# Second-layer inputs rounded by conversion to int8, with a new order on each engine around it

## What was changed

VectorE's multiplication by the factor now writes 8-bit integers into a buffer of two tiles (`sb_h8`), and ScalarE widens them to f16; the constant and the subtraction on VectorE are gone. The order changes too: `v_ffn2` is split into its statistics and its last operation, which are called apart; the fourth tile of a window is finished on VectorE and ScalarE in the next window, and so is its widening; the row that scales the first product (`t_rbc`, `a_rbc`) is made one window ahead, and the first window's quantisation no longer starts inside the second. The quantised first-layer inputs have one buffer (`sb_xq`) in place of two, which is filled when the last matmul of the window before has read it.

```diff
@@ -244,8 +245,9 @@
     place[0] = zone2
     sb_hs = at("b_hs", [128, KH * WT], F32, KH * WT * 4)
     sb_x2t = at("b_x2t", [128, 2 * D], F32, 2 * D * 4)
-    sb_xq = at("b_xq", [128, 2 * KD * WX], F16, 2 * KD * WX * 2)
+    sb_xq = at("b_xq", [128, KD * WX], F16, KD * WX * 2)
     sb_abs = at("b_abs", [128, 2 * WT], F32, 2 * WT * 4)
+    sb_h8 = at("b_h8", [128, 2 * KH * 128], I8, 2 * KH * 128)
 
     psum = nc.alloc_psum_tensor("psum", [128, 4096], F32).ap()
     ps = [psum[:, i * 512:(i + 1) * 512] for i in range(8)]
@@ -458,8 +460,6 @@
                                 in_=capd(s_wq, j * 512, [[2 * NCK * 2048, 128], [DH, KD], [1, 512]])).then_inc(*W1LD[j].dma())
         s_xqst(e, 3)
         s_xqst(e, 4)
-        e.wait_ge(*XQST.at(3))
-        s_xqld(e, 1)
         e.wait_ge(*LN_A.at("q", 16))
         for k in range(2):
             e.wait_ge(*X2ST[k].end())
@@ -477,10 +477,10 @@
                 e.wait_ge(*OUT[t % 2].last())
             e.dma_start(out=sb_x2t.ap()[:, (t % 2) * D:(t % 2) * D + D],
                         in_=capd(s_x2, (1 + t * 128) * D, [[D, 128], [1, D]])).then_inc(*X2LD[t % 2].dma(t))
-            if t == 0 or t == 4:
-                w = t // 4
+            if t in (0, 2, 6):
+                w = (t + 2) // 4
                 e.wait_ge(*F_T.at("mm", w, KH - 1))
-                s_xqld(e, w + 2)
+                s_xqld(e, w + 1)
         for t in range(14, 16):
             e.wait_ge(*H_V.at("out", t))
             e.dma_start(out=capd(d_out, t * 128 * D, [[D, 128], [1, D]]),
@@ -529,7 +529,7 @@
                     in_=caps(sb_xqs, 0, [[KD * WT, 128], [WT, KD], [1, n]])).then_inc(*XQST.dma(w))
 
     def s_xqld(e, w):
-        e.dma_start(out=caps(sb_xq, (w % 2) * KD * WX, [[2 * KD * WX, 128], [WX, KD], [1, WX]]),
+        e.dma_start(out=caps(sb_xq, 0, [[KD * WX, 128], [WX, KD], [1, WX]]),
                     in_=capd(s_xq, w * WT, [[TLOC, 128], [128 * TLOC, KD], [1, WX]])).then_inc(*XQLD[w % 2].dma(w))
 
 
@@ -644,11 +644,19 @@
         e.wait_ge(*LN_A.at("xq", 16))
         for w in range(4):
             t_ffn1(e, w)
+
             if w:
                 t_ffn2(e, 4 * w - 2, 0)
-                t_kred(e, w)
-                t_ffn2(e, 4 * w - 2, 1)
-                t_kbc(e, w)
+            t_kred(e, w)
+            if w:
+                for kh in range(16):
+                    t_ffn2_step(e, 4 * w - 2, 1, kh)
+            t_kbc(e, w)
+            if w < 3:
+                t_rbc(e, w + 1)
+            if w:
+                for kh in range(16, KH):
+                    t_ffn2_step(e, 4 * w - 2, 1, kh)
                 for half in range(2):
                     t_ffn2(e, 4 * w - 1, half)
         for t in range(12, 16):
@@ -749,13 +757,9 @@
 
     def t_ffn1(e, w):
         x = sb_xq.ap()
-        if w:
-            e.wait_ge(*F_V.at("ev", w - 1, KH - 1))
-        e.wait_ge(*F_V.at("rc"))
-        t_rbc(e, w)
-        if w == 1:
-            t_kred(e, 0)
-            t_kbc(e, 0)
+        if w == 0:
+            e.wait_ge(*F_V.at("rc"))
+            t_rbc(e, 0)
         e.wait_ge(*XQLD[w % 2].at(w))
         done = 0
         for mh in range(KH):
@@ -770,7 +774,7 @@
                 e.wait_ge(*F_V.at("ev", w, mh - 2))
             for k in range(KD):
                 for half in range(2):
-                    c = (w % 2) * KD * WX + k * WX + half * 257
+                    c = k * WX + half * 257
                     o = b * 512 + 255 + half * 257
                     e.matmul(psum[:, o:o + 257], sb_w1q.ap()[:, k * DH + mh * 128:k * DH + mh * 128 + 128],
                              x[:, c:c + 257], start=k == 0, stop=k == KD - 1).then_inc(*F_T.up("mm", w, mh))
@@ -803,7 +807,7 @@
     def t_ffn2_step(e, t, half, kh):
         w, i = t // 4, t % 4
         if half == 0 and kh == 0:
-            e.wait_ge(*K_V.at("hq", w, i))
+            e.wait_ge(*K_A.at("hq", w, i, 1))
             if t > 1:
                 e.wait_ge(*H_V.at("stt", t - 2))
         if t == 0 and half == 0 and kh % 8 == 0:
@@ -958,7 +962,7 @@
         for w in range(4):
             v_ffn1(e, w)
             v_hquant(e, w)
-        for t in range(12, 16):
+        for t in range(11, 16):
             v_ffn2(e, t)
 
     def v_wscales(e):
@@ -1132,8 +1136,14 @@
 
     def v_ffn1(e, w):
         for g in range(KH + 3):
+            if w > 1 and g == 0:
+                v_ffn2_stats(e, 4 * (w - 2) + 3)
+            if w > 1 and g == 2:
+                v_ffn2_out(e, 4 * (w - 2) + 3)
             if w and g == 22:
-                v_ffn2(e, 4 * (w - 1))
+                v_ffn2_stats(e, 4 * (w - 1))
+            if w and g == 24:
+                v_ffn2_out(e, 4 * (w - 1))
             if g < KH:
                 b = ((w * 33 + g + 1) % 2) * 2
                 e.wait_ge(*F_T.at("mm", w, g))
@@ -1165,6 +1175,8 @@
 
     def v_hquant(e, w):
         am, m, k, i2, r2 = (fcol(w, f) for f in range(5))
+        if w:
+            v_ffn2_stats(e, 4 * (w - 1) + 1)
         e.wait_ge(*K_T.at("red", w))
         e.tensor_reduce(am, ps[kbank(w)].rearrange("p (a b) -> p a b", a=4), axis=AXX, op=ALU.max).then_inc(*K_V.up())
         e.wait_ge(*K_V.last())
@@ -1176,24 +1188,33 @@
         e.tensor_scalar(k, k, 127.0, None, op0=ALU.mult).then_inc(*K_V.up("k", w))
         e.tensor_tensor(r2, i2, i2, op=ALU.mult).then_inc(*K_V.up("r2", w))
         if w:
-            v_ffn2(e, 4 * (w - 1) + 1)
+            v_ffn2_out(e, 4 * (w - 1) + 1)
+
         e.wait_ge(*K_A.at("kbc", w))
         for i in range(4):
+            if i > 1:
+                e.wait_ge(*K_A.at("hq", w, i - 2, 1))
+            elif w:
+                e.wait_ge(*K_A.at("hq", w - 1, i + 2, 1))
             for half in range(2):
-                x = hs_slice(i, half)
-                e.tensor_tensor(x, x, bass.AP(sb_kbc.ap().tensor, i * 128, [[WT, 128], [0, 16], [1, 128]]), op=ALU.mult
+                e.tensor_tensor(h8_of(i, half), hs_slice(i, half),
+                                bass.AP(sb_kbc.ap().tensor, i * 128, [[WT, 128], [0, 16], [1, 128]]), op=ALU.mult
                                 ).then_inc(*K_V.up("hk", w, i, half))
-        for i in range(4):
-            if w and i > 1:
-                v_ffn2(e, 4 * (w - 1) + i)
-            x = sb_hq.ap()[:, i * KH * 128:(i + 1) * KH * 128]
-            e.wait_ge(*K_A.at("hq", w, i, 1))
-            e.tensor_scalar(x, x, HALF16, None, op0=ALU.subtract).then_inc(*K_V.up("hq", w, i))
+        if w:
+            v_ffn2_stats(e, 4 * (w - 1) + 2)
+            v_ffn2_out(e, 4 * (w - 1) + 2)
+
+    def h8_of(i, half):
+        return caps(sb_h8, (i % 2) * KH * 128 + half * 2048, [[2 * KH * 128, 128], [128, 16], [1, 128]])
 
     def hs_slice(i, half):
         return caps(sb_hs, half * 16 * WT + i * 128, [[KH * WT, 128], [WT, 16], [1, 128]])
 
     def v_ffn2(e, t):
+        v_ffn2_stats(e, t)
+        v_ffn2_out(e, t)
+
+    def v_ffn2_stats(e, t):
         w, i = t // 4, t % 4
         b = 4 + (t % 2) * 2
         for half in range(2):
@@ -1207,6 +1228,10 @@
         e.tensor_scalar(nb, mv(0, t)[:, 0:1], -1.0, None, op0=ALU.mult).then_inc(*H_V.up())
         e.wait_ge(*H_V.last())
         e.reciprocal(rs, rs).then_inc(*H_V.up("var", t))
+
+    def v_ffn2_out(e, t):
+        b = 4 + (t % 2) * 2
+        rs = hcolumn(t, 0)
         x = sb_x2t.ap()[:, (t % 2) * D:(t % 2) * D + D]
         e.wait_ge(*H_A.at("x", t))
         e.scalar_tensor_tensor(x, pair(b), rs, x, op0=ALU.mult, op1=ALU.add).then_inc(*H_V.up("stt", t))
@@ -1309,14 +1334,13 @@
                          ).then_inc(*LN_A.up("q", t))
         for t in (15, 16):
             a_xq(e, t)
+        a_rbc(e, 0)
         for w in range(4):
-            a_rbc(e, w)
-            if w == 1:
-                a_hquant(e, 0)
             a_ffn1(e, w)
-            if w:
-                a_hquant(e, w)
-        for t in range(12, 16):
+            a_hquant(e, w)
+        for half in range(2):
+            a_hcast(e, 3, 3, half)
+        for t in range(11, 16):
             a_ffn2(e, t)
 
     def a_wabs(e, c):
@@ -1408,10 +1432,14 @@
         for g in range(KH + 1):
             if w and g == 22:
                 a_ffn2(e, 4 * (w - 1))
+            if w > 1 and g == 1:
+                a_ffn2(e, 4 * (w - 2) + 3)
+            if w and g in (3, 5):
+                a_hcast(e, w - 1, 3, g // 4)
             if g < KH:
                 e.wait_ge(*F_V.at("ev", w, g))
                 if w and g == 0:
-                    e.wait_ge(*K_A.last())
+                    e.wait_ge(*K_V.at("hk", w - 1, 3, 1))
                 e.activation(hs_of(g), ev_of(w, g)[:, 0:WT], AF.Copy, scale=cwb[:, g * 3:g * 3 + 1]
                              ).then_inc(*F_A.up("tap0", w, g))
             if g:
@@ -1429,24 +1457,30 @@
                              ).then_inc(*F_A.up("abs", w, g - 2))
 
     def a_hquant(e, w):
+        if w:
+            a_ffn2(e, 4 * (w - 1) + 1)
         e.wait_ge(*K_T.at("bc", w))
         if w:
             e.wait_ge(*K_V.at("hk", w - 1, 3, 1))
```

(31 more changed lines are left out.)

## What the kernel has to compute

```python
def act_quant(x):
    scale = 127.0 / clip(max(abs(x), axis=-1, keepdims=True), 1e-05)
    return clip(round(x * scale), -128, 127) / scale
def bit_linear(x, w):            # weights become -1, 0 or 1 times one scale
    return einsum('bsd,hd->bsh', act_quant(x), weight_quant(w))

h = bit_linear(x, w1)            # 1024 -> 4096
h = silu(depthwise_conv1d(h, conv_w, conv_b))   # 3 taps along the tokens
h = bit_linear(h, w2)            # 4096 -> 1024: these inputs h are the ones concerned
x = x + layernorm(h)
```

## Baseline

| what | before |
|---|---|
| time, median of three runs (lowest to highest) | 1714.32 us (1708.51 to 1719.2) |
| the profiled execution: its time, span of its slowest core | 1708.52 us, 1707.0 us |
| spans of all cores | 1682.7 to 1707.0 us |
| busy: PE / VectorE (DVE) / ScalarE (ACT) | 1301.1 / 903.4 / 821.1 us |
| first product, L775 | 2048 matmuls, 264.1 us busy |
| second product, L811 | 1024 matmuls, 254.0 us busy |
| multiply by the factor, L1184 on DVE | 32 times, mean 2283 ns |
| product scaled out of PSUM, L1142 on DVE | 128 times, mean 686 ns |
| taps, L1147 and L1150 on DVE | 128 times each, mean 743 and 751 ns |
| largest items of the chain of waits | PE 40%; DVE 26%; DMA 13%; issue 11%; ACT 7% |

### One profiled run, no edit

The page is one execution under the profiler, slowest core; times in us unless marked ns, Lnnn a source line. Parts: engine busy times, 40 slices in busy tenths (PEclk is TensorE's granted clock), DMA queues, the critical chain, the costliest instruction groups (busy, mean ns, idle before and its releaser), DMA issues.

```text
span 1707.0 us, 21954 instructions; the slowest of 8 cores (1682.7 to 1707.0 us)
## 1 busy us (share of the span) xinstructions
PE 1301.1 (76%) x7572; PEld 733.3 (43%) x7572; DVE 903.4 (53%) x1420; ACT 821.1 (48%) x1072; POOL 66.8 (4%) x117
## 2 busy tenths in 40 slices
PE   2785799996796996686777774754987689598777
PEld 1263344554463453232223333543753465266433
DVE  1175510131220021485858673998986687688662
ACT  1333443344454951164646562765662664466431
POOL 0100000000000000011101110000000000000000
PEclk9768999998987997697888786996998799799889
DMA  9633377557877545557778676110000200100011
GB/s 269 198 123 109 90 207 205 178 151 234 251 229 195 186 125 169 193 196 248 213 274 225 216 241 175 64 38 1 1 26 25 74 7 20 50 26 26 25 58 65
DMA packets 86560, 230.71 MB, mean 135 GB/s; under 512 B 9711, under 2 KB 44831, under 8 KB 77732
## 3 DMA queue, kind: packets, MB, share of 16 engines
q1 hardware_dynamic: 66116, 119.74, 22.7%
q0 software_dynamic: 20336, 109.58, 21.2%
HBM read 182.93 MB, written 46.38 MB: 134 GB/s over the span
## 4 chain that ended last, share of the span: by engine, by line
PE 40%; DVE 26%; DMA 13%; issue 11%; ACT 7%; SPq 2%; DVEq 1%; ACTq 0%; POOL 0%; POOLq 0%
PE psum L588 13%; PE psum L635 8%; PE psum L811 7%; DMA f_wr<-w_in_t 4%; PE psum L775 4%; DVE b_hs L1147 4%; DVE b_ev L1142 4%; DMA f_lab<-s_logat 4%; DVE b_hs L1150 3%; DVE b_hs L1184 2%; DVE b_acc L1164 2%; PE psum L679 2%; PE psum L720 2%; DVE t_sc L1098 1%; DMA b_wck<-w_t 1%
## 5 line engine op out<-in xcount | busy, mean ns | idle before, releaser
L775 PE MATMUL psum<-b_xq,b_w1q 128*128 128x257 f16 x2048 | 264.1, 285 | 88.7 <-DVE b_ev L1142 51.8
L811 PE MATMUL psum<-b_w2q,b_hq 128*128 128x512 fp8e4 x1024 | 254.0, 400 | 26.5 <-DVE b_x2t L1212 26.5
L775 PEld LDWEIGHTS psum<-b_xq,b_w1q 128*128 128x128 fp8e4 x2048 | 206.1, 102 | 150.3 <-issue 98.8
L811 PEld LDWEIGHTS psum<-b_w2q,b_hq 128*128 128x128 f16 x1024 | 104.5, 102 | 142.8 <-issue 50.5
L588 PE MATMUL psum<-f_xh,f_wh 128*128 128x410 bf16 x640 | 134.1, 355 | 22.1 <-ACT f_o L1245 19.5
L588 PE MATMUL psum<-f_xh,f_wl 128*128 128x410 bf16 x640 | 128.6, 345 | 0.0
L1419 ACT ACTIVATE b_hs<-b_hs,c_cw 128x512 f32<-128x512 f32 x128 | 92.2, 721 | 67.6 <-DVE b_hs L1150 67.4
L588 PE MATMUL psum<-f_xl,f_wh 128*128 128x410 bf16 x640 | 124.1, 336 | 0.0
L1245 ACT ACTIVATE f_o<-psum,c_vec 128x410 f32<-128x410 f32 x80 | 47.3, 596 | 145.2 <-PE psum L588 131.6
L1050 DVE TENSOR_TENSOR f_wl<-f_wr,f_wh 128x1024 bf16<-128x1024 f32 x16 | 19.5, 1225 | 158.3 <-ACT f_wh L1351 158.3
L1150 DVE SCALAR_TENSOR_TENSOR b_hs<-b_ev,c_cw,b_hs 128x512 f32<-128x512 f32 x128 | 96.1, 751 | 13.3
(11 more groups left out here) (196 smaller groups left out, 1714.5 us busy)
## 6 DMA issues: line engine op xcount, KB each, us to landing
f_pk<-w_t POOLq DMA_DIRECT2D x32, 1024.0 KB, 8.6
b_wck<-w_t POOLq DMA_DIRECT2D x32, 1024.0 KB, 8.2
f_xr<-x_rev_t POOLq DMA_DIRECT2D x15, 2048.0 KB, 12.9
f_xt<-xo_t SPq DMA_DIRECT2D x5, 1640.0 KB, 10.9
s_sz<-f_o SPq DMA_DIRECT2D x40, 205.0 KB, 5.4
s_xp<-f_o SPq DMA_DIRECT2D x40, 205.0 KB, 4.7
f_wr<-w_in_t SPq DMA_DIRECT2D x16, 512.0 KB, 9.9
f_lab<-s_logat SPq DMA_DIRECT2D x16, 512.0 KB, 9.6
```

Source lines behind the costliest of these rows:

```text
L775: e.matmul(psum[:, o:o + 257], sb_w1q.ap()[:, k * DH + mh * 128:k * DH + mh * 128 + 128], x[:, c:c + 257], start=k == 0, stop=k == KD - 1) ...
L811: e.matmul(ps[4 + (t % 2) * 2 + half], sb_hq.ap()[:, i * KH * 128 + kh * 128:i * KH * 128 + kh * 128 + 128], sb_w2q.ap()[:, kh * D + half ...
```

## Timing with the edit

Faster: a run takes 3.4% less time than it did.

The kernel after took 1650.64 us (median of four runs, 1645.27 to 1656.77) against 1711.41 us before: a ratio of 0.9655, with a 95% interval of 0.9581 to 0.973, so about 59 us less.

A forecast was written before the change was run, and what follows sets the result against it. VectorE was taken to set the feed-forward pace, trading waits with ScalarE between windows. Savings of 38 us (two long gaps), 6 (gap 0-1), 10 (end) and 8 (windows) sum to 62, taken as 58: 1656 us, between 1638 and 1684.

The forecast's parts named there:

- gap between windows 1 and 2: From last maximum to next window's first scaling: 35 us, 21 us less, with about 6 us of waits left.
- the two long gaps: Between windows 1 and 2 and windows 2 and 3: 38 us saved for both, after what comes back inside the window.
- Between windows 0 and 1: VectorE can begin the next window straight after the last multiplication: 6 us saved.
- After the last window: The 43 us until the last tiles become about 33: 10 us saved.
- The sum of 58 us: Whole kernel: savings sum to 62 us, taken as 58 because ScalarE may hold up the taps.
- calling a tile's statistics two groups before its last operation: In each of three windows the split covers a 3.7 us wait for ScalarE: 8 us in all.
- what comes back inside the windows: Finishing and widening the fourth tile inside the next window returns about 2 of the 21 us saved in a long gap.
- The 4 us taken off for taps held up by ScalarE: At a window's start ScalarE, now late, may hold up the taps: 62 us of gain taken as 58.
- The single input buffer: First-layer inputs: one buffer costs nothing, as it is free some 20 us before it is needed.
- The strongest way to a slower kernel: Multiplications writing 8-bit integers take twice 2.28 us, all 32 on the path: 73 us more, kernel at 1729 us.

## Review

### Why the prediction was right

The forecast was 1656 us and the kernel took 1651. The difference of 59 us is made between the windows, as it said, mostly by taking away waits of VectorE for ScalarE. In the gap between windows 1 and 2 VectorE had 15.2 us of waits for ScalarE to shift a tile and 4.6 us for it to convert one, and now has 4.2 and none, with 1.7 us for the copy of the broadcast factor. The forecast named those waits and what would be left of them (about 6 us), but not which steps of the new order would remove most of them; the experiments had to show that.

"By stages" below means this: the feed-forward part of each profiled execution is cut by VectorE's timeline into four windows, the three gaps between them and the end, and the median of the eight cores is taken for each.

**The main cause is the new order of the work.** With the order alone and the old rounding by a constant, the feed-forward stages took 51.5 us less than before; with the conversion alone in the old order they took 19.5 us less; with both, 58.6. The two overlap by 12 us. By stages, 7 of them are in windows 1 to 3: with the old rounding in the new order the last tile is converted between the windows, and the windows are shorter by that. The other 5 are in the two long gaps, 1-2 and 2-3 (in the short gap and the end the parts cancel, 1.1 us either way), where the conversion removes the waits of VectorE for ScalarE before a subtraction (twice 2.3 us in a gap) and the new order covers them; that last step is read from the two traces and was not tried by itself. Once the order is new, the conversion adds 7 us by stages; the timed ratios say about 11, with an interval of several us.

Of the 58.6 us, four single steps taken back one at a time show these: 13.4 for handling the second tile before the factor instead of after it, 10.8 for the broadcast behind 16 matmuls instead of 32, 8.3 for splitting a tile's statistics from its last operation in the windows, 0.7 for finishing the fourth tile in the next window. With the 7.1 of the conversion that is 40.3. Of the other 18, 8 us are in windows 1 to 3 and are mostly one thing counted twice: going back to the old rounding and putting the fourth tile back both take the same widening out of the windows (7.3 and 8.3 us). About 9 us are in the two long gaps and were not isolated. The row of factors for the next window, made one window ahead, is in them: with the conversion alone VectorE waited 2.8 us for it in each of these gaps, and in the kernel after not at all. No run put the row back by itself.

**Point by point.**

- The gap between windows 1 and 2 was forecast at 35 us from 56, with about 6 us of waits; it is 33.5 us, with 6.4 us of waits. Gap 2-3 is 34.1, from 54.7.
- Between windows 0 and 1 the forecast was 6 us less; it is 4.5, the four subtractions. VectorE scales the next window's first two groups straight after the multiplications and then waits 1.3 us for TensorE, inside the window.
- After the last window 10 us less was forecast; it is 9.4. The sum of 58 us against 58.6 by stages is closer than its terms: these two were 2.1 us too high, the two long gaps (42 us before what comes back, 42.8 measured) and the windows (nothing net, 1.9 measured) 2.7 too low.
- In the windows, calling a tile's statistics two groups before its last operation was to save 8 us. Taking it back cost 9.2 us in the windows: right. But windows 1 to 3 are only 1.7 us shorter in all. The term that was mis-sized is what comes back inside the windows: the sum had 2 us in each of two windows, and putting the fourth tile's work back between the windows made windows 1, 2 and 3 shorter by 2.2, 2.9 and 3.2 us, 8.3 in all. The sum had left out window 1, which has the widening too. The 4 us taken off for taps held up by ScalarE were for this very thing, so the sum still came out.
- The single input buffer was to cost nothing, and it cost nothing: its loads took 5.4 us at the median from issue to landing, and TensorE ran the first two groups of window 1 at 1161.9 us, when VectorE was not ready for them until 1178.1 us. In gap 1-2 it was 1305.4 and 1313.8 us.
- The strongest way to a slower kernel, a multiplication that takes twice as long with an 8-bit result, did not come: 2284 ns against 2283. The Trainium skill, "VectorE: DVE Perf Modes", under "What auto-detection actually checks", has an operation of two tensors leave the basic rate only where every tensor is 16 bits wide with a step of one. The inputs here are f32, so by that rule neither output does. The trace agrees: both take 2.28 us for 2048 elements a partition. (The f16 subtraction, 1.22 us for 4096 elements, has one source and is no test of it.)

The timed ratios and the stages agree: 0.9909 allows 10 to 21 us for the conversion alone (19.5 by stages), and 0.9717 allows 41 to 56 us for the order alone (51.5).

### What to carry to other kernels

When two engines hand work to each other in turn, look for the operation that one of them could have begun earlier and put it ahead of the longer row: here the second tile's statistics before the factor and a short product of another engine ahead of its long one gave 24 us, with no instruction removed. An operation with a round trip through another engine can be split, its first half called a group or two before its second; here that saved 3 us in each of three windows. Moving work from a gap into a loop pays only as far as the engines in the loop have slack in every round, not on average: ScalarE was idle for about a third of a window (in window 1 it was busy for 67.5 of 101 us), and a 1.9 us operation between two taps still made VectorE wait 1.8 us. And the gains of steps taken back one at a time need not add up to the whole: here one operation was in two of them.

### What the runs showed of the hardware

ScalarE's table loads come without a pause. In window 1 of the kernel after, ScalarE goes from a first tap (a copy with a scale) to SiLU (start, length):

```profile
1245.15 0.71 ACT L1443 ACTIVATE b_hs<-b_ev,c_cw 128x512 f32<-128x512 f32 x1
1245.88 1.28 ACT L1447 ACT_TABLE_LOAD   x1
1247.18 0.72 ACT L1447 ACTIVATE b_hs<-b_hs,c_cw 128x512 f32<-128x512 f32 x1
```

The load itself is 1.28 us, with 0.02 us before and after it. All 144 loads on the eight cores of this execution last 1.283 us, and the next instruction begins 0.01 us after each. The Trainium skill, "ScalarE: Activation LUTs", under "What ACT_TABLE_LOAD costs", gives 1283 ns for the load, which the trace agrees with, and 1380 ns of draining beside it, of which nothing shows here; the measurement decides.

VectorE writes 8-bit integers at the rate of floats, as said above, and ScalarE reads them at the same rate too: widening 128x2048 of them to f16 took 1910 ns at the median, and so did reading floats with the constant added.

TensorE's granted clock rose where its idle time went. In the gap between windows 1 and 2 it was 0.74 with 25 us without matmuls and is 0.89 with 5 us; the mean of the slowest core's span went from 0.869 to 0.887 (means over stretches at either level: 1 is 2.4 GHz, 0.5 is 1.2), and the second product's matmuls from a mean of 400 ns to 387. In the gap between windows 0 and 1, where TensorE still stands idle for 13.1 us in one piece, it stays low, 0.61 before and 0.64 after.

This clock acts back on VectorE's path. In the kernel after, the multiplications wait for the broadcast, and the broadcast for 16 matmuls. In gap 1-2 they began 7.4 us after the last maximum on a core whose granted clock in between was 0.80, and 9.0 us after it on one with 0.65. Effects of about 1 us at the start of a gap therefore need not be effects of the step that was changed.
